# Graph layer with an on-chip edge sort: fewer semaphores on the placement and column-match matmuls, and a one-hot that waits for the next matmul

**Profile.** How to read it: one execution, slowest core, us unless ns; L and a number is a source line. 1 busy time by engine, 2 the same in 40 slices (tenths; PEclk the granted TensorE clock), 3 DMA queues, 4 the chain that set the end, 5 groups by cost and what they waited for, 6 DMA issues and landing times.

```text
span 3084.2 us, 77463 instructions
## 1 busy us (share of the span) xinstructions
PE 2663.6 (86%) x21500; PEld 2105.9 (68%) x21800; DVE 2137.4 (69%) x7363; ACT 1610.6 (52%) x3444; POOL 2010.1 (65%) x2075
## 2 busy tenths in 40 slices
PE   6898999998688888888888888888888888888898
PEld 3455555555477777777777777777777777777787
DVE  8898999898566666666666666666666666666665
ACT  3677777777444444444444444444444444444443
POOL 1144444444577777777777777777777777777772
PEclk7999999999899999999999999999999999999998
DMA  3011111111222222222222222222222222222343
GB/s 93 18 32 33 33 32 27 38 38 25 39 60 59 59 58 59 59 59 60 59 59 58 59 59 59 60 59 58 59 59 59 59 60 58 59 58 55 76 124 92
DMA packets 366119, 171.82 MB, mean 56 GB/s; under 512 B 289558, under 2 KB 330190, under 8 KB 365998
## 3 DMA queue, kind: packets, MB, share of 16 engines
q0 software_dynamic: 69600, 123.49, 15.8%
q1 hardware_dynamic: 274206, 36.33, 7.7%
q10 hardware_dynamic: 22192, 10.53, 1.2%
HBM read 139.14 MB, written 31.04 MB: 55 GB/s over the span
## 4 chain that ended last, share of the span: by engine, by line
PE 77%; issue 12%; DVE 5%; ACT 4%; DMA 1%; POOL 0%; another core or an unknown queue 0%; DVEq 0%; ACTq 0%; SPq 0%; POOLq 0%
PE bk L1216 15%; PE bk L1236 14%; PE bk L1227 14%; PE bk L1214 9%; PE bk L1204 5%; PE bk L1079 4%; PE bk L1113 2%; PE bk L1145 2%; ACT BIG L1355 2%; PE bk L1284 2%; PE bk L1225 2%; PE bk L1067 1%; PE bk L1247 1%; PE bk L1068 1%; DVE BIG L774 1%
## 5 line engine op out<-in xcount | busy, mean ns | idle before, releaser
L554 POOL DMA_INDIRECT GA<-q_d,IX x1758 | 1672.3, 951 | 548.4 <-issue 532.4
L921 DVE SCALAR_TENSOR_TENSOR GA<-c_bc,EW,GA 128x128 f32<-128x128 f32 x1758 | 557.5, 348 | 431.4 <-DMA GA<-q_d,IX 428.3
L930 DVE TENSOR_TENSOR BIG<-bk,BIG 128x128 f32 x1758 | 513.0, 292 | 377.8 <-issue 156.8
L1214 PE MATMUL bk<-identf,GA 128*128 128x128 f32 x1758 | 500.8, 285 | 253.1 <-issue 234.9
L1216 PE MATMUL bk<-OHS,P 128*128 128x128 bf16 x5274 | 692.5, 225 | 0.0
L1445 ACT ACTIVATE ED<-bk,eb1c 128x512 f32<-128x512 f32 x440 | 302.1, 687 | 698.1 <-PE bk L1216 670.0
L1216 PEld LDWEIGHTS bk<-OHS,P 128*128 x5274 | 501.7, 96 | 107.9 <-issue 0.2
L519 POOL DMA_INDIRECT rec_d<-BIG,GA x208 | 242.9, 1168 | 412.2 <-issue 320.4
L1236 PE MATMUL bk<-ED 128*128 128x128 f32 x3516 | 505.0, 287 | 0.0
L1227 PEld LDWEIGHTS bk<-W,ED 128*128 128x128 f32 x3516 | 464.5, 193 | 24.1 <-issue 7.6
L1227 PE MATMUL bk<-W,ED 128*128 128x128 f32 x3516 | 465.3, 276 | 11.9 <-issue 0.7
(11 more groups left out here) (249 smaller groups left out, 2748.4 us busy)
## 6 DMA issues: line engine op xcount, KB each, us to landing
GA<-q_d,IX POOLq DMA_INDIRECT x1758, 2.5
q_d<-QS SPq DMA_DIRECT2D x14, 448.0 KB, 3.0
u_d<-QS ACTq DMA_DIRECT2D x98, 64.0 KB
OHS<-u_d SPq DMA_DIRECT2D x18, 256.0 KB, 3.2
rec_d<-ED SPq DMA_DIRECT2D x16, 220.0 KB, 9.9
RW<-rec_d SPq DMA_DIRECT2D x110, 32.0 KB
rec_d<-BIG,GA POOLq DMA_INDIRECT x208, 2.3
HT<-hT_d ACTq DMA_DIRECT2D x99, 32.0 KB
```

What stands on the lines that cost most here:

```text
L554: e.indirect_dma_start(G[k % 4 * U + u], None, q_d, bass.IndirectOffsetOnAxis(ap=IX[g // BG % 2][:, k * U + u:k * U + u + 1], axis=0))\
L921: ins = e.scalar_tensor_tensor(out=G[k % 4 * U + u], in0=c_bc[:, :], scalar=ew[:, w:w + 1], in1=G[k % 4 * U + u], op0=ALU.mult, op1=ALU.add)
L930: e.tensor_tensor(AGG[:, ds(v, P)], banks[6 + k % 2][:, u * P:(u + 1) * P], AGG[:, ds(v, P)], ALU.add).then_inc(s["ad"], 1)
L1214: e.matmul(z, G[k * U + u], identf[:, :], is_transpose=True, start=True, stop=False)
```

**Starting point.**

| | before |
|---|---|
| median of 3 runs | 3085.95 us (3085.19 to 3086.2) |
| profiled execution, its own time / its span | 3086.02 / 3084.2 us |
| granted TensorE clock, mean | 0.984 |
| busy, whole span: TensorE / VectorE / ScalarE / GpSimd | 86% / 69% / 52% / 65% |
| busy of the 250 us from 250 to 500: TensorE / VectorE / ScalarE / GpSimd | 230.1 / 228.2 / 187.1 / 111.9 us |
| busy of the 250 us from 500 to 750: the same | 227.6 / 225.3 / 185.5 / 118.3 us |

**Computes.**

```python
h = jnp.maximum(_layernorm(x, axis=-1), 0.0)
...
edge_in = jnp.concatenate([h[row], h[col], dist], axis=1)      # row = src, col = dst
e = silu(edge_in @ eW1 + eb1)
e = silu(e @ eW2 + eb2)
agg = segment_sum(e, row, num_segments=h.shape[0])
node_in = jnp.concatenate([h, agg], axis=1)
out = silu(node_in @ nW1 + nb1) @ nW2 + nb2
return x + out
```

**Modification.** The last matmul of `place` no longer raises `so`, and nothing waits for `so` any more: `colval` waits for the row match that stands behind that placement in TensorE's list, `records` for the chunk sums behind it (`dd`), and `rowhot` has only its wait for the row match. `matchcol` raises `dc` for its first two calls only, and from the third `colhot` waits for `da`, the row match directly behind the column match.

```diff
@@ -768,7 +768,8 @@
 
             def colval(m):
                 e.wait_ge(s["co"], m + 1)
-                ge(e, s["so"], 2 * (m - 2))
+                if m >= 3:
+                    e.wait_ge(s["da"], 2 * (m - 1))
                 if m == 0:
                     e.wait_ge(s["vw"], NPL)
                 e.tensor_tensor(BV[m % 3].rearrange("p c (v b k) -> p c v b k", v=NPL, k=2),
@@ -787,7 +788,6 @@
 
                 if q >= 4:
                     e.wait_ge(s[f"scat{q % 4}"], 16 * CHB * (q // 4))
-                e.wait_ge(s["so"], 8 * (q + 1))
                 e.wait_ge(s["dd"], q + 1)
                 e.tensor_copy(REC[q % 4].rearrange("p (b w) -> p b w", w=NPL), PZ[q % 2].rearrange("p (w b) -> p b w", w=NPL))\
                  .then_inc(s["rec"], 1)
@@ -1076,9 +1076,8 @@
                 e.wait_ge(s["bv"], v // 2 + 1)
                 e.wait_ge(s["a1"], v + 1)
                 for k in range(GC):
-                    last = e.matmul(PZ[q % 2], AO[v % 4][:, k, :], BV[v // 2 % 3][:, v % 2 * GC + k, :],
+                    e.matmul(PZ[q % 2], AO[v % 4][:, k, :], BV[v // 2 % 3][:, v % 2 * GC + k, :],
                                     start=(v % 8 == 0 and k == 0), stop=(v % 8 == 7 and k == GC - 1))
-                last.then_inc(s["so"], 1)
 
             flipped, matched = [], [0]
 
@@ -1104,8 +1103,9 @@
                     e.wait_ge(s["sl"], 16)
                 matched[0] += 1
                 ge(e, s["co"], m)
-                e.matmul(banks[4][:, 0:8 * CW], codes(2 * m), SELC.rearrange("p c b -> p (c b)"),
-                         start=True, stop=True).then_inc(s["dc"], 1)
+                last = e.matmul(banks[4][:, 0:8 * CW], codes(2 * m), SELC.rearrange("p c b -> p (c b)"), start=True, stop=True)
+                if m < 2:
+                    last.then_inc(s["dc"], 1)
 
             def matchrow(v):
 
@@ -1345,13 +1345,15 @@
 
             def colhot(m):
 
-                e.wait_ge(s["dc"], m + 1)
+                if m < 2:
+                    e.wait_ge(s["dc"], m + 1)
+                else:
+                    e.wait_ge(s["da"], 2 * (m - 1))
                 ge(e, s["bv"], m - 1)
                 e.activation(OHB[m % 2], banks[4][:, 0:8 * CW], ACT.Relu).then_inc(s["co"], 1)
 
             def rowhot(v):
                 e.wait_ge(s["da"], v + 1)
-                ge(e, s["so"], v - 3)
                 e.activation(AO[v % 4].rearrange("p c a -> p (c a)"), banks[7][:, 0:GC * P], ACT.Relu).then_inc(s["a1"], 1)
 
             def paired(j):
```

**Effect.** New time over old: 1.0092, so slower.

| | before | after |
|---|---|---|
| median of 6 runs each | 3084.65 us (3083.41 to 3086.2) | 3113.34 us (3111.12 to 3114.34) |
| ratio, 95% interval | | 1.0092 [1.0079, 1.0105] |
| span of the profiled execution | 3084.2 us | 3112.3 us |
| busy, whole span: TensorE / VectorE / ScalarE / GpSimd | 86% / 69% / 52% / 65% | 86% / 69% / 52% / 64% |

A forecast was written before the change was run, and what follows sets the result against it. The prediction took TensorE as backbone of the sorting stage's chain, VectorE nearly as busy. Terms: 0 - 0 + about 6 us, giving 3092 us, 8 times in 10 between 3078 and 3106; chances 0.2 faster, 0.35 within 0.2%, 0.45 slower.

The forecast's parts named there:

- Dropping semaphores on TensorE gives about 0 us: Sorting stage, TensorE: placement and column matches already run at full pace with their semaphores, so removing these gives about 0 us.
- Fewer waits on the row one-hot might gain 8 us: Row match, row one-hot, next row match loop: 0.05 us on 129 + 38 TensorE stalls gives 8 us, time 3080 us.
- The column one-hot starts 0.22 us later: ScalarE, sorting stage: the column one-hot now waits for the row match, 0.22 us behind the column match.
- About 122 starts move: ScalarE sat idle for the column match 122 times, so about 122 starts move by 0.22 us, 27 us at most.
- At most 30 visits of 0.22 us reach the end, 6.6 us: Delay reaches the end where the chain of waits runs over the column one-hot: at most 30 visits x 0.22 us, 6.6 us.
- new visits: Some further column one-hot starts joining the chain of waits; added without a size, less what later slack swallows.
- opposite surprise: Column one-hot on ScalarE: all 122 delayed starts pass through to the end, 3112 us.

**Why the prediction was wrong: a right mechanism, sized by too few visits.**

**The main cause.** The column one-hot on ScalarE waits for the row match behind its own column match, so it starts one 512-column matmul, 0.21 us, later; ScalarE's list carries that into the row one-hot and from there into TensorE's next row match. The kernel before with nothing but this wait put in took 3112.6 us, ratio 1.0093 [1.0076, 1.011], and the whole change took 3113.34 us. The whole change with only this wait taken back took 3083.1 us, ratio 0.9997 [0.9988, 1.0007].

**"Dropping semaphores on TensorE gives about 0 us": right.** It was read from matmuls that followed each other at full pace with the semaphores in place, 0.43 us for 4x256 columns and 0.22 us for 512. With all placement signals gone, and the late wait taken back, the time was that of before. The change still relies on something: a later matmul's semaphore stands for an earlier matmul. The Trainium skill, TensorE: Matmul & The Clock Gate, section "The mechanism", says that matmuls start and end in program order. The trace agrees as far as starts go: each of 205 row matches starts behind its column match. The Trainium skill, TensorE: Matmul & The Clock Gate, section "The cost: per-tile semaphore tail", has increments of packed tiles serialise at 26.3 ns each. Carried over to these matmuls, which are not packed, that gives an estimate of 11 us for 416 dropped increments. The run with them dropped shows none of it, at most 3.7 us by its interval, so here the measurement decides.

**"Fewer waits on the row one-hot might gain 8 us" (the strongest way to a faster time): wrong.** A row one-hot that had to wait started 0.42 us after the start of its row match in the kernel before (603.79 and 604.21) and 0.42 us after it in the changed one (602.63 and 603.05), with one wait fewer. Over the 128 row one-hots that stood idle in either kernel the median is 0.43 us in both. The assumed 0.05 us per wait is not there.

**"The column one-hot starts 0.22 us later": right.** ScalarE idled 44.3 us more ahead of it, 0.214 us for each of 207 calls. "About 122 starts move" was too few: 122 calls had waited for the column match, but a call that did not wait before can do so now; 181 calls waited for the row match after the change.

**"At most 30 visits of 0.22 us reach the end, 6.6 us": this step failed.** The forecast was 3092 us with a range to 3106 us, and the time was 3113.34 us. The term measured 28.7 us, over four times its size. A visit is one passage of the chain of waits through the column one-hot. The 30 came from its share of that chain in the kernel before (under 2.6% of 700 us) divided by the 0.6 us of one call. But a visit need not be shown at its full length. Followed piece by piece, the chain went through the column one-hot 77 times between 100 and 800 us, 16.0 us in total, and 48 of these pieces are shorter than 0.1 us. One of them, in the kernel before (L1350 is the column one-hot, L1355 the row one-hot; start us, us, what):

```profile
605.11 0.23 PE bk L1107
605.34 0.02 issue
605.37 0.02 ACT BIG L1350
605.39 0.20 issue
605.59 0.02 ACTq L53
605.61 0.25 issue
605.86 0.59 ACT BIG L1355
```

The chain runs through the column match, the column one-hot and the row one-hot (ACTq is a semaphore wait in ScalarE's list), but of the 0.49 us between the starts of the two one-hots it books 0.02 us to the first and nearly all the rest to "issue". So the share is no count: with the late wait alone taken back the kernel was as fast as before and the chain passed the column one-hot 72 times, yet the share is 4.4% (L1349 here, from 100 to 828 us):

```profile
by line: PE bk L1079 16.4%; PE bk L1112 10.3%; PE bk L1144 7.2%; PE bk L1067 6.2%; ACT BIG L1353 6.1%; PE bk L1068 5.7%; issue 5.5%; PE bk L1106 4.6%; ACT BIG L1349 4.4%; DVE BIG L775 3.8%; PE bk L1135 3.3%; ACT H L1374 2.9%; ACT SQ L1366 2
```

As an estimate, 77 visits of 0.214 us are 16.5 us. The other part is the new visits, which the prediction named and put at nothing, setting them against later slack. From 100 to 828 us the chain passes the column one-hot 130 times in the changed kernel and 112 times in the kernel before with only the late wait; at 0.214 us each that is 27.8 and 24.0 us, beside measured losses of 28.7 and 28.9 us. The counts were taken after the fact, and the profiles of the kernel before and of the changed one have 299 matmul records fewer than the others, so they give the size and no exact sum.

New visits arise because the column one-hot stands ahead of the row one-hot in ScalarE's list. A later start there moves the row one-hot too (median 0.81 us behind its row match's weight load before, 1.03 us after, in the steps that have both), and the row one-hot is what TensorE waited for: 23.4 us in 38 waits of matmuls before the change, 46.9 us in 97 after. All calls together were delayed by 207 x 0.214 = 44 us. The measured 28.7 us is 65% of that.

**The "opposite surprise", 3112 us if all the waiting starts passed through, came near the right time by luck.** It rests on a count of 122 that the trace after does not bear out: 44.3 us went in and 13.8 us were taken up by shorter idle times ahead of the row one-hot and the copy of the bits. It stood outside the range, which was too narrow upward.

**How the delay passes on** is read from the waits of the changed kernel: TensorE's row match waits 23.5 us more for the row one-hot and its bit flips 6.4 us more for the column one-hot, 29.9 us together, while the sorting stage grew by 29.1 us. Half of the delay (a row match split in two, the first half as the signal) cost 17.6 us against a control with the same split. In the sorting stage alone it cost 15.1 us, 52% of the 29.1 us of the whole change; the other 2.5 us lie outside it and stay open (for the whole change the rest of the run was 1.0 us shorter). So there is no threshold at half the delay or above it; smaller delays were not tried. Putting the row one-hot first in ScalarE's list was no cure: that took 3117.83 us. Bit flips and normalisation matmuls then waited 27.2 and 25.5 us for what had moved back.

**What to carry to other kernels.**

When a wait is moved to a later instruction of the producer, start from (delay) x (all calls), here 44 us for a loss of 28.7 us, and subtract only the slack that the rows show on everything behind that call in the consumer's list. Do not take the call's share of the chain of waits, divided by its duration, as the count of visits: here it gave 30 where the chain passed 77 times, and the delay itself raised that to 130. In this kernel one signal on every fourth matmul, and a wait for work long done, cost nothing that could be measured; so a signal that lets a consumer start one matmul earlier is worth keeping (here 28.7 us for 206 signals). Look at what stands behind a delayed instruction in its engine's list before looking at who reads its output.

**What the runs showed that was not expected.**

- Each of 412 row one-hots lost one wait, and the time from matmul start to one-hot start stayed at 0.42 us. The profile counts 416 fewer instructions (77,463 and 77,047), 412 of them semaphore waits in ScalarE's list and 4 in VectorE's, so instructions did go. They cost no time that can be measured. The Trainium skill, Perfetto Trace Analysis, section "Identifying Dependency Chains", says that an instruction with waits on several engines may get separate semaphore instructions ahead of it. The count on ScalarE agrees.
- Splitting a 512-column matmul in two of 256, 416 times, cost 1.5 us at the median, ratio 1.0006 [0.9997, 1.0016]: the second weight load of 0.10 us ran while the first matmul streamed, and the two matmuls started 0.11 us apart.
